# A graph network's preparation, spread over two DMA queues and into the first rounds

**Profile.** How to read it: one execution, slowest core, us unless ns; L and a number is a source line. 1 busy time by engine, 2 the same in 40 slices (tenths; PEclk the granted TensorE clock), 3 DMA queues, 4 the chain that set the end, 5 groups by cost and what they waited for, 6 DMA issues and landing times. The chain is left out here.

```text
span 1305.8 us, 36238 instructions
## 1 busy us (share of the span) xinstructions
PE 1138.9 (87%) x9138; PEld 1028.0 (79%) x9163; DVE 1028.1 (79%) x3189; ACT 1030.2 (79%) x4093; POOL 828.8 (63%) x847
## 2 busy tenths in 40 slices
PE   1499999999999999999999977999999899899900
PEld 1399999999999999999999966888866666688700
DVE  3499999999999999888888854888867777799810
ACT  0267887777887778999999985888899999988810
POOL 1457878888888875655666646777437773027775
PEclk9999999999999999999999997999999999999955
DMA  2434444444444433444443337899899999887510
GB/s 65 171 90 142 151 149 149 145 145 144 153 150 147 149 124 129 140 144 140 143 138 138 130 113 227 272 283 271 263 325 322 328 321 313 286 274 239 159 46 29
DMA packets 139122, 236.55 MB, mean 181 GB/s; under 512 B 20138, under 2 KB 34957, under 8 KB 138920
## 3 DMA queue, kind: packets, MB, share of 16 engines
q1 hardware_dynamic: 126248, 210.84, 49.2%
q0 software_dynamic: 12800, 24.85, 6.8%
HBM read 140.39 MB, written 96.54 MB: 181 GB/s over the span
## 5 line engine op out<-in xcount | busy, mean ns | idle before, releaser
L905 POOL TENSOR_TENSOR x<-v,ln_raw 128x512 f32<-128x512 f32 x123 | 128.9, 1048 | 159.1 <-DVE inv L804 156.9
L763 DVE BATCH_NORM_STATS2 ln_raw<-results 128x6 f32<-128x256 f32 x492 | 182.6, 419 | 4.3 <-ACT results L717 4.2
L1067 PE MATMUL bank<-wbuf,x1T 128*128 128x128 f32 x1184 | 182.4, 277 | 1.3 <-issue 1.3
L1067 PEld LDWEIGHTS bank<-wbuf,x1T 128*128 128x128 f32 x1184 | 169.8, 194 | 7.0 <-issue 1.9
L913 POOL TENSOR_TENSOR xb<-xg,bias 128x512 f32<-128x512 f32 x123 | 160.2, 1302 | 6.8 <-PE bank L629 6.8
L1238 POOL DMA_INDIRECT out_dram<-results,out_idx x100 | 98.7, 987 | 102.5 <-DMA out_dram<-x 72.3
L1102 ACT ACTIVATE junk<-bank 128x128 f32<-128x128 f32 x592 | 157.0, 300 | 0.0
L604 PE MATMUL bank<-wbuf,results 128*128 128x128 f32 x984 | 143.7, 277 | 0.0
L811 DVE SCALAR_TENSOR_TENSOR results<-bank,inv,bias 128x128 f32<-128x128 f32 x492 | 138.5, 344 | 5.7
L820 DVE SCALAR_TENSOR_TENSOR v<-bank,inv,xb 128x128 f32<-128x128 f32 x492 | 137.8, 343 | 4.8 <-PE bank L636 2.2
L604 PEld LDWEIGHTS bank<-wbuf,results 128*128 128x128 f32 x984 | 137.5, 194 | 4.6
(11 more groups left out here) (186 smaller groups left out, 3143.6 us busy)
## 6 DMA issues: line engine op xcount, KB each, us to landing
x_table<-x SPq DMA_DIRECT2D x122, 256.0 KB, 2.0
h_table<-results SPq DMA_DIRECT2D x122, 256.0 KB
rows<-h_table SPq DMA_DIRECT2D x122, 256.0 KB
xg<-x_table SPq DMA_DIRECT2D x122, 256.0 KB
xg<-in_x_dram SPq DMA_DIRECT2D x97, 256.0 KB, 2.7
out_dram<-x SPq DMA_DIRECT2D x97, 256.0 KB
inv_count<-inv_line SPq DMA_DIRECT2D x27, 256.0 KB, 4.5
rows<-x_table SPq DMA_DIRECT2D x25, 256.0 KB
```

The source lines that it names most:

```text
L763: ins = V.bn_stats(ln_raw[:, at.i % 2, layer, pair, :], row_pair(of, pair))
L905: Q.tensor_tensor(x1[:, n % 3], v3[:, n % 2], on_rows(ln_part(1 - at.i % 2, 1)[:, 2]), ALU.subtract).then_inc(x1_centred, 1)
L1067: mm = pe.matmul(zb[:, j * F:(j + 1) * F], x1T[:, n % 2, j * F:(j + 1) * F], wr, start=k == EARLY, stop=j == J - 1 and k not in EDGES)
```

**Starting point.**

- time, median of 3 runs: 1307.8 us (1307.09 to 1308.7)
- time of the profiled execution: 1307.55 us
- its span on the core: 1305.8 us
- TensorE matmuls busy: 1138.9 us, 87%
- VectorE busy: 1028.1 us, 79%
- ScalarE busy: 1030.2 us, 79%
- GpSimd busy: 828.8 us, 63%
- mean granted TensorE clock: 0.967
- DMA, from 0 to 10, 10 to 20, 20 to 30 us: 63, 34, 32 GB/s
- DMA, from 30 to 40, 40 to 50, 50 to 60 us: 360, 242, 39 GB/s
- TensorE matmuls busy in those six stretches: 0.00, 4.08, 0.57, 0.19, 4.58, 4.43 us

**Reference program.**

```python
def layer0(x, edge_attr, u, W1, b1, g1, be1, W2, b2, g2, be2, W3, b3, dst):
    agg = segment_sum(edge_attr, dst, num_segments=x.shape[0])
    h = concatenate([x, agg, broadcast(u)], axis=1)
    h = layer_norm(relu(h @ W1 + b1), g1, be1)
    h = layer_norm(relu(h @ W2 + b2), g2, be2)
    return h @ W3 + b3

def sage_conv(x, src, dst, W_l, b_l, W_r):
    agg = segment_sum(x[src], dst, num_segments=N)
    cnt = segment_sum(ones(E), dst, num_segments=N)
    out = (agg / maximum(cnt, 1.0)[:, None]) @ W_l.T + b_l + x @ W_r.T
    return out / maximum(norm(out, axis=-1), 1e-12)

x = layernorm(x + layer0(x, edge_attr_128, ...))
h = relu(sage_conv(x, src, dst, W_l0, b_l0, W_r0))
h = relu(sage_conv(h, src, dst, W_l1, b_l1, W_r1))
return layernorm(x + h)
```

**Change tried.**

- The short weight rows and all index lists are issued by ScalarE's queue, the large weights by SyncE's. The last, short row of three lists is loaded together with the 128 entries ahead of it.
- SyncE's queue then loads the first two groups of x rows within the preparation. The scratch for weights moves from the x buffer to the part of the mask that isn't filled yet.
- VectorE makes mask and lists ahead of the weights' work; TensorE turns the lists, and the chunks' ends, ahead of the weights.
- Of the mask, 3 groups are spread in the preparation and the other 22 in six pieces, in rounds 3 to 8 of the first phase, each behind that round's load.
- The inverse counts are made on 100 partitions of 128 places, no longer on 25 of 512, all in round 0, and their parts go through DRAM.

```diff
--- before.py
+++ after.py
...
+        parts_line = nc.dram_tensor("parts_line", [3, SLOTS], BF16, kind="Internal").ap()
...
-        spare = xg[:, :, :, :].rearrange("p s j f -> p (s j f)")
+        same = sb("same", [P, SLOTS], BF16)
+        spare = same[:, 5 * G:5 * G + 48 * F].bitcast(F32)
...
-        src_l, dst_l, next_l = [wide[0:EG * J, 23 * G + i * P:23 * G + (i + 1) * P].bitcast(I32) for i in range(3)]
-        listed = [wide[0:EG * J, 23 * G + (3 + i) * P:23 * G + (4 + i) * P] for i in range(3)]
+        listed = [wide[0:EG * J, 23 * G + 2 * i * P:23 * G + (2 * i + 1) * P] for i in range(3)]
+        src_l, dst_l, next_l = [wide[0:EG * J, 23 * G + (2 * i + 1) * P:23 * G + (2 * i + 2) * P].bitcast(I32) for i in range(3)]
+        list_ends = [wide[:, 23 * G + 2 * i * P:23 * G + (2 * i + 2) * P].bitcast(I32) for i in range(3)]
         is_last = wide[0:EG * J, 23 * G + 6 * P:23 * G + 7 * P]
-        e_g, starts, span_g = [wide[:, (12 + i) * G:(13 + i) * G] for i in range(3)]
+        e_l, last_pos, span_l = [wide[0:EG * J, 12 * G + i * P:12 * G + (i + 1) * P] for i in range(3)]
+        starts = wide[:, 13 * G:13 * G + P + 1]
...
-        same_in = [sem(f"same_in{s}") for s in range(2)]
-        FIRST = 3
+        same_in = [sem(f"same_in{s}") for s in range(3)]
+        MASK = [(0, 3 * G), (3 * G, 5 * G)] + [(g * G, min(g + 4, EG) * G) for g in range(5, EG, 4)]
+        MASK_ROUND = 3
+        PRELOAD = 2
+        by_group, one_row = "(g n) -> g n", "(a n) -> a n"
+        line = same_line.rearrange("g n -> (g n)").rearrange(one_row, a=1)
+        x_in = [sem(f"x_in{s}") for s in range(6)]
         chain = sem("chain")
+        ends_ready, ends_done = sem("ends_ready"), sem("ends_done")
...
-                for i, name in enumerate(["b2", "b3"]):
-                    row = A["L0_gnn_" + name].rearrange("(a d) -> a d", a=1)
-                    sp.dma_start(brow[:, i, :], row.to_broadcast([P, F])).then_inc(weights_in, 16)
-                sp.dma_start(lift[:, 0:1], A["L1_gnn_b_l0"].rearrange("(d a) -> d a", a=1)).then_inc(weights_in, 16)
-                for i, name in enumerate(["L1_gnn_b_l1", "L0_gnn_b1"]):
-                    row = A[name].rearrange("(a d) -> a d", a=1)
-                    sp.dma_start(bias_wide[0:96, i, :], row.to_broadcast([96, F])).then_inc(weights_in, 16)
...
-                sp.dma_start(dst_g[0:EG - 1, :], A["dst"][0:whole].rearrange(by_group, n=G)).then_inc(groups_in, 16)
...
-                sp.dma_start(block_now[BLOCKS - 1:BLOCKS, 0:BTAIL], A["dst"][many:E].rearrange(one_row, a=1)).then_inc(groups_in, 16)
...
-                for sbuf, name, first in ((src_l, "src", 0), (dst_l, "dst", 0), (next_l, "dst", 1)):
-                    rest_of = E - many - first
-                    sp.dma_start(sbuf[0:E // P, :], A[name][first:first + many].rearrange(by_group, n=P)).then_inc(dst_in, 16)
-                    sp.dma_start(sbuf[E // P:E // P + 1, 0:rest_of], A[name][first + many:E].rearrange(one_row, a=1)).then_inc(dst_in, 16)
+                for n in range(PRELOAD):
+                    sp.dma_start(xg[:, n].rearrange("p j f -> p (j f)"), node_rows(A["x"], n)).then_inc(x_in[n], 16)
                 sp.wait_ge(same_ready, 1)
                 sp.dma_start(same_line, same_g[0:EG, :]).then_inc(same_lined, 16)
                 sp.wait_ge(same_lined, 16)
+                a, b = MASK[0]
+                sp.dma_start(same[:, a:b], line[:, a:b].to_broadcast([P, b - a])).then_inc(same_in[0], 16)
+            @block.scalar
+            def _(act):
+                for i, name in enumerate(["b2", "b3"]):
+                    row = A["L0_gnn_" + name].rearrange("(a d) -> a d", a=1)
+                    act.dma_start(brow[:, i, :], row.to_broadcast([P, F])).then_inc(weights_in, 16)
+                act.dma_start(lift[:, 0:1], A["L1_gnn_b_l0"].rearrange("(d a) -> d a", a=1)).then_inc(weights_in, 16)
+                for i, name in enumerate(["L1_gnn_b_l1", "L0_gnn_b1"]):
+                    row = A[name].rearrange("(a d) -> a d", a=1)
+                    act.dma_start(bias_wide[0:96, i, :], row.to_broadcast([96, F])).then_inc(weights_in, 16)
+                act.wait_ge(consts, 1)
+                whole = (EG - 1) * G
+                size = E - whole
+                act.dma_start(dst_g[0:EG - 1, :], A["dst"][0:whole].rearrange(by_group, n=G)).then_inc(groups_in, 16)
+                act.dma_start(dst_g[EG - 1:EG, 0:size], A["dst"][whole:E].rearrange(one_row, a=1)).then_inc(groups_in, 16)
+                act.dma_start(prev_g[0:1, 1:G], A["dst"][0:G - 1].rearrange(one_row, a=1)).then_inc(groups_in, 16)
+                act.dma_start(prev_g[1:EG - 1, :], A["dst"][G - 1:whole - 1].rearrange(by_group, n=G)).then_inc(groups_in, 16)
+                act.dma_start(prev_g[EG - 1:EG, 0:size], A["dst"][whole - 1:E - 1].rearrange(one_row, a=1)).then_inc(groups_in, 16)
+                many = (BLOCKS - 1) * P
+                act.dma_start(block_now[0:BLOCKS - 1, :], A["dst"][0:many].rearrange(by_group, n=P)).then_inc(groups_in, 16)
+                act.dma_start(block_end[BLOCKS - 1:BLOCKS, 0:P + BTAIL], A["dst"][many - P:E].rearrange(one_row, a=1)).then_inc(groups_in, 16)
+                act.dma_start(block_prev[1:BLOCKS, :], A["dst"][0:many].rearrange(by_group, n=P)).then_inc(groups_in, 16)
+                many = E // P * P
+                for sbuf, ending, name, first in zip((src_l, dst_l, next_l), list_ends, ("src", "dst", "dst"), (0, 0, 1)):
+                    rest_of = P + E - many - first
+                    act.dma_start(sbuf[0:E // P, :], A[name][first:first + many].rearrange(by_group, n=P)).then_inc(dst_in, 16)
+                    act.dma_start(ending[E // P:E // P + 1, 0:rest_of], A[name][first + many - P:E].rearrange(one_row, a=1)).then_inc(dst_in, 16)
...
             @block.tensor
             def _(pe):
                 pe.wait_ge(consts, CONSTS)
-                pe.wait_ge(weights_in, W_LOADS)
...
                 pe.wait_ge(lists_ready, 1)
                 for k in range(3):
                     mm = pe.transpose(bank[4][:, k * P:k * P + EG * J], listed[k], identity[0:EG * J, 0:EG * J])
                 mm.then_inc(lists_turned, 1)
+                pe.wait_ge(ends_ready, 1)
+                pe.transpose(bank[5][:, 0:P], ends, identity[:, :]).then_inc(ends_done, 1)
+                pe.wait_ge(weights_in, W_LOADS)
...
-                dve.wait_ge(weights_in, W_LOADS)
-                dve.wait_ge(consts, CONSTS)
                 V.memset(eps[:, :], LN_EPS)
+                V.memset(starts, 0.0)
+                V.memset(start_before[:, 0:1], 0.0)
                 V.memset(u_wide[:, :], 0.0)
...
+                dve.wait_ge(consts, CONSTS)
+                dve.wait_ge(groups_in, 16 * 8)
+                V.tensor_tensor(same_g, dst_g, prev_g, ALU.is_equal).then_inc(same_ready, 1)
+                V.tensor_copy(pivot[:, :], block_now[:, 0:1])
...
+                dve.wait_ge(dst_in, 16 * 6)
+                V.tensor_copy(listed[0], src_l)
+                link(V.tensor_tensor(is_last, dst_l, next_l, ALU.not_equal))
+                link(V.tensor_scalar(listed[1], dst_l, 0.0, None, ALU.max))
+                link(V.tensor_scalar(listed[2], is_last, -float(N + P), float(N + P), ALU.mult, ALU.add))
+                V.tensor_tensor(listed[2], listed[2], listed[1], ALU.add).then_inc(lists_ready, 1)
+                link(V.scalar_tensor_tensor(out=last_pos, in0=e_l, scalar=1.0, in1=is_last, op0=ALU.add, op1=ALU.mult))
+                link(V.tensor_tensor_scan(starts[0:EG * J, 1:P + 1], last_pos, last_pos, 0.0, ALU.max, ALU.max))
+                V.tensor_copy(ends, starts[:, P:P + 1].to_broadcast([P, P])).then_inc(ends_ready, 1)
+                dve.wait_ge(weights_in, W_LOADS)
...
-                for j in range(J):
-                    link(V.tensor_tensor(bias3[:, j, :], bank[3][:, F:2 * F], brow[:, 1, :], ALU.add))
-                dve.wait_ge(groups_in, 16 * 8)
...
+                V.tensor_tensor(bias3[:, :, :], on_each(bank[3][:, F:2 * F]), on_each(brow[:, 1, :]), ALU.add)
...
-                    if S.kind(n) is not None:
+                    if S.kind(n) is not None and n >= PRELOAD:
...
+                    if 1 <= at.i - MASK_ROUND + 1 < len(MASK):
+                        assert at.reg is None
+                        a, b = MASK[at.i - MASK_ROUND + 1]
+                        sp.dma_start(same[:, a:b], line[:, a:b].to_broadcast([P, b - a])).then_inc(same_in[min(at.i - MASK_ROUND + 1, 2)], 16)
                     if at.i == 9:
-                        assert at.reg is None
                         sp.wait_ge(parts_ready, 1)
-                        sp.dma_start(inv_line, span_g[0:EG, :]).then_inc(counts_moved, 16)
+                        sp.dma_start(inv_line.rearrange("g (j n) -> (g j) n", n=P), span_l).then_inc(counts_moved, 16)
+                        sp.dma_start(parts_line.rearrange("a (r n) -> r a n", n=P), inv_parts).then_inc(counts_moved, 16)
+                    if at.i == 11:
```

(117 more changed lines are left out.)

**Estimate beforehand.** The prediction took TensorE to bound the kernel through the first phase. About 7, about 12 and 7 to 8 us sum to 26 to 27; less 2 to 4 back, 24 us remain: 1284 us, range 1278 to 1291.

**After the run.** Change in run time: -0.7%.

| | before | changed |
|---|---|---|
| median | 1307.44 us (1306.8 to 1308.7, 4 runs) | 1298.89 us (1296.54 to 1299.82, 4 runs) |
| span of the profiled execution | 1305.8 us | 1298.0 us |

The ratio is 0.993, 95% interval 0.9911 to 0.9948: faster by 8.6 us, where 24 us were forecast.

A forecast was written before the change was run, and what follows sets the result against it.

The forecast's parts named there:

- The preparation ends near 24 us, 7 us saved: Preparation: index loads on a second queue land by 10 to 12 us, so it ends near 24 us, not 31.09: about 7 us.
- Short rows hold the queue 2.64 us: Index loads in the preparation: one short index row alone was said to take the queue 2.64 us.
- The first transposes start with the phase, 12 us saved: Start of first phase: with early x rows and the mask spread later, TensorE starts with the phase, saving about 12 us.
- The inverse counts save 7 to 8 us, the gathers take 2 to 4 back: First edge round: shorter, earlier count chain saves 7 to 8 us; its gathers and the mask's pieces cost 2 to 4.
- From the start comes off the whole: First phase, TensorE-bound: whatever is taken from its start shortens the whole, if rounds keep their length; the start lasts 59.16 us.
- the way to the other side that had been named: Rounds 3 to 8: mask pieces on SyncE's queue delay TensorE more than the start saved, giving 1311 us; slower: chance 0.02.

**Why the prediction was wrong.**

The direction was right and the size wrong: 24 us were forecast and 8.6 us measured. What was saved came from the first transposes of x, which now start with the first phase (12.35 us); what was missing was lost in the preparation, which was to end 7 us earlier and ended 5.15 us later, and in the first edge round, whose gathers took back all that the shorter inverse counts saved.

**The main cause: slow index rows, and the weight work put behind them.** Five index transfers have 97 rows of 512 B, and one has 23 rows of 2 KB. They go one after another at about 20 GB/s (23 GB/s and 0.07 of the 16 DMA engines from 12 to 15 us), an estimated 2.4 us for each of 97 rows (48.5 KB), and in both kernels the queue's next issue took 1.5 to 3.9 us behind them. Before the change VectorE worked on the weights meanwhile, and only 2.69 us of waiting showed. The change makes VectorE wait 15.20 us and then 5.73 us for index rows and do the weight work afterwards, so that the first phase starts at 36.24 us and not at 31.09. With the 97 rows split into 96 and 1, and the 23 into 16 and 7, the phase started near 23.9 us and the kernel took 1288.73 us; with only the order of work put back it started at 26.90 us and the kernel took 1291.45 us. The Trainium skill, in "DMA: Bandwidth & Descriptors", section "Why a DMA increments its semaphore by 16 and not by 1", says that a transfer runs on the largest number of engines, up to 16, that divides the size of the outermost dimension (sizes of 1 left out) on both of its sides. By that rule 97 rows, a prime number, go to one engine, and so do 23, and 96 rows go to all 16. The traces agree: a share of 0.07 is about that of one engine in 16, and with the split the last index row, there at 24.75 us before it, is there by 12.36 us.

**"The preparation ends near 24 us, 7 us saved": the step that failed.** It took the index rows to land at 10 to 12 us once they had a queue of their own; VectorE had those of the mask at 16.84 us and the last ones at 24.75 us. The preparation became 5.15 us longer, a miss of 12.2 us, the largest. The clue was in the profile of before (the windows view: us; PE, PEld, DVE, ACT, POOL busy; granted clock; DMA share, GB/s):

```profile
20.00:28.00 8.00, 0.00 (x0) 0.00 (x0) 4.93 (x20) 0.00 (x0) 0.00 (x0) 1.00 0.08 21
```

The DMA engines moved only 21 GB/s, with hardly anything but index rows under way, and VectorE ended up waiting for them. On a queue of their own the rows ran no faster: from the first index issue to the last row there it took 21.60 us (3.15 to 24.75) on ScalarE's queue, and 18.38 us (9.72 to 28.10) on SyncE's before. The second queue let them start 6.57 us earlier, and only 3.35 us of it were left at the end. The Trainium skill, in the same "DMA: Bandwidth & Descriptors", section "Issuing engines are not separate DMA queues", says that issuing from several engines saves only the time of the issuing; the traces agree by these same figures.

**"Short rows hold the queue 2.64 us": wrong cause.** The long issue is, in all cases but one (1.57 us), that of whatever stands right behind a transfer of 97 rows. Merged into rows of 848 B, the short ones took 2.13 and 2.31 us, as before 2.12 and 2.29; with the 97 rows split in the kernel before, short rows of 336 B took 0.25 us.

**"The first transposes start with the phase, 12 us saved": right.** The wait of 12.39 us became 0.04 us. But most of it was the mask's spread moved out of the way: with the early loads of x taken out of the changed kernel, so that only the mask in pieces was left of this step, the transposes came 2.6 us into the phase, and the kernel took 1297.2 us, no more than with them.

**"The inverse counts save 7 to 8 us, the gathers take 2 to 4 back": the first half right, the second too small.** The counts no longer hold anything up: in the changed kernel VectorE stood idle 7.53 us ahead of the scan for which TensorE had waited 4.25 us before. But the gap they had filled is now filled by the gathers of the first edge round. Before, these were issued from 32.19 us, 11 us ahead of the first transposes, and were hidden behind the wait for x. Now they are issued from 37.16 us, 0.9 us behind the first transposes, and the gathered rows, in competition with the mask's pieces (DMA share 1.01, 360 GB/s from 40 to 50 us), came at 47.68 us. From the first round's matmuls with the first weights to those of the first edge round it took 14.02 us, as 13.89 before: the whole of 7 to 8 us was lost, and not half of it. With the pieces three rounds later it took 11.81 us, and the kernel 1295.85 us.

**The sum** is then 12.35 us saved at the first transposes, 5.15 us lost in the preparation and about 0.2 lost behind, 7.0 us, which is what the trace shows in every later round that was compared (up to 157 us); the medians differ by 8.6 us, the spans of the profiled executions by 7.8, and where the rest arises is not shown. With the split of the rows and the later pieces together the kernel took 1282.97 us, 24.5 us less than the kernel before: the saving forecast was there to be had, but not by the change as it was made.

**"From the start comes off the whole": right.** The rounds after the start are as full as before (197.73 of 200 us), and the 7.0 us stay. The mask's pieces didn't hold TensorE up for more than the start saved, the way to the other side that had been named; what they cost is about 3 us, in the first edge round.

**What to carry to other kernels.**

- Read the DMA rate of a stretch in which compute waits for loads. When it is some 20 GB/s, count the rows of the transfers before giving them another queue: 97 rows want to be 96 and 1. That, with 23 rows as 16 and 7, was worth 10.2 us here.
- Work that is ready first should go first: moving a wait ahead of independent work exposes it (7.4 us between the two orders, 1298.89 against 1291.45).
- When one wait is removed, look for what it had hidden, here gathers that had been issued 11 us ahead of the first transposes; and spread deferred bulk transfers in rounds behind the first ones, not in them (3.0 us).

**What the runs showed of the hardware that wasn't expected.**

- A transfer of 97 rows of 512 B ran at about 20 GB/s, and with 96 and 1 rows the last of five such lists was there by 12.36 us, not 24.75; and the issue behind it on its queue took up to 3.96 us, which fell to 0.27 to 0.38 us with the split. On SyncE's queue, in the kernel before, such issues took up to 3.10 us, and at most 0.32 us with the split.
- Beside it, 512 KB of x on another queue went with a last index row 1.93 us later (24.75 against 22.82 us); between two traces with the same preparation it differed by 0.64 us.
- After a wait of 3.4 us TensorE's matmuls of 128 columns ran at half the clock for some microseconds: the granted clock was 0.50, the lower level of 1.2 GHz, from 50 to 55 us, and 1.00 from 56 us on; eight of them took 1.91 us at 50.48 us and 1.16 us at 56.86 us. Where the wait was 0.6 us, with the pieces later, it stayed at 1.00.
